# A scan's drive split over two engines, a reordered stage before it, and router matmuls inside the norm stages

## What was changed

In the stage feeding the scan, the buffers of the series for small arguments grow from two to four quarters, so that all squares are computed before the first logarithm and each ScalarE function is used in one pass. Three of the eight gate activations move to the earlier Silu work, and an Exp on two columns stands at the stage's end. The products du, of which GpSimd formed three and VectorE one, are all formed by VectorE. The order of projections, gates and step sizes on TensorE and of VectorE's pieces follows.

In the scan, VectorE forms the drive for 384 of the 512 columns of a block (both channel halves), GpSimd for the other 128, from a copy of B's row in SBUF that ScalarE makes.

The routers' matmuls move from the start of the expert stage into the norm stage before it, after each quarter's transposes.

```diff
 def norm_stage(...)
+        def route(pe, q):
+            if q == 0:
+                pe.wait_ge(router["s_r"], 16)
+            pe.wait_ge(s_out, q + 1)
+            for t in range(q * TQ, q * TQ + TQ):
+                pe.matmul(router["Rb"][:, t, :], dst_T[:, t * P:(t + 1) * P], router["R"][:], start=True, stop=True)
...
                     last.then_inc(s_T, 1)
+                    if router is not None and q >= 1:
+                        route(pe, q - 1)
+                if router is not None:
+                    route(pe, Q - 1)
 def moe_part(...), TensorE
-            pe.wait_ge(s_r, 16)
-            for t in range(NT):
-                last = pe.matmul(Rb[:, t, :], w["QT"][:, t * P:(t + 1) * P], R[:], start=True, stop=True)
-            last.then_inc(s_rm, 1)
 def ssm_in_stage(...), TensorE
                 project(2)
                 conv(1)
+                project(3)
                 pe.wait_ge(s_one, 3)
-                pe.wait_ge(s_wsum, 3)
-                pe.matmul(zb[:, 0, 0:3], ones[:], wsum[:], start=True, stop=True).then_inc(s_wm, 1)
-                project(3)
                 x_dbl(0)
+                x_dbl(1)
                 project(4)
-                pe.wait_ge(s_wr, 1)
                 step_sizes(0)
-                x_dbl(1)
+                gate(0)
                 project(5)
                 step_sizes(1)
+                gate(1)
                 x_dbl(2)
+                pe.wait_ge(s_dc, 6)
+                pe.wait_ge(s_wsum, 3)
+                pe.matmul(ub[:, 2, 0:3], ones[:], wsum[:], start=True, stop=True).then_inc(s_wm, 1)
+                gate(2)
                 step_sizes(2)
+                gate(3)
                 x_dbl(3)
+                gate(4)
                 step_sizes(3)
-                for n in range(2 * Q):
+                for n in (5, 6, 7):
                     gate(n)
 ScalarE, after silu(3, 1)
+                x_rows(2)
+                gate(2)
                 exp(0)
-                exp(1)
-                x_rows(2)
-                act.activation(v["a"][:], v["a"][:], ACT.Exp).then_inc(s_a, 1)
                 act.wait_ge(s_one, 3)
                 square(0)
-                z_parts(2)
+                exp(1)
                 x_rows(3)
                 square(1)
+                z_parts(2)
                 exp(2)
+                square(2)
                 z_parts(3)
                 exp(3)
-                log(0)
-                log(1)
-                square(2)
-                log(2)
+                act.activation(v["a"][:], v["a"][:], ACT.Exp).then_inc(s_a, 1)
                 square(3)
-                log(3)
-                for n in range(2 * Q):
-                    ...
+                for q in range(Q):
+                    log(q)
+                for n in range(3, 2 * Q):
+                    gate(n)
+                act.activation(junk[:, 0:2], cb[:], ACT.Exp)
 GpSimd
-                for q in range(Q - 1):
-                    pool.wait_ge(s_sp, q + 1)
-                    pool.tensor_tensor(v["du"][:, :, quarter(q)], v["delta"][:, :, quarter(q)],
-                                       v["u"][:, :, quarter(q)], ALU.mult)
 VectorE
                     dve.tensor_tensor(delta, delta, v["du"][:, :, quarter(q)], ALU.add).then_inc(s_sp, 1)
+                    dve.wait_ge(s_sp, q + 1)
+                    dve.tensor_tensor(v["du"][:, :, quarter(q)], delta, v["u"][:, :, quarter(q)], ALU.mult)
...
-                series(1)
-                softplus(0)
-                softplus(1)
-                series(2)
-                softplus(2)
                 series(3)
-                softplus(3)
+                for q in range(Q):
+                    softplus(q)
 def ssm_scan_stage(...)
+    DCOL = 3 * SBLK // 4
 ScalarE
+                def b_rows(i):
+                    act.wait_ge(s_bm, i + 1)
+                    wait(act, s_dp, i - 1)
+                    act.activation(bs[:, i % 2, :], Bp[:, DCOL:], ACT.Copy).then_inc(s_b, 1)
...
                     act.activation(cs[:, i % 2, :], Cp[:], ACT.Copy).then_inc(s_c, 1)
+                    if i + 2 < NSTEP:
+                        b_rows(i + 2)
 VectorE
-                    dve.wait_ge(s_bm, i + 1)
+                    dve.wait_ge(s_b, i + 1)
                     wait(dve, s_h, i - 1)
-                    dve.tensor_tensor(dB[:, i % 2], v["du"][:, :, block(k)], both(Bp[:]), ALU.mult).then_inc(s_db, 1)
+                    dve.tensor_tensor(dB[:, i % 2, :, 0:DCOL], v["du"][:, :, k * SBLK:k * SBLK + DCOL],
+                                      both(Bp[:, 0:DCOL]), ALU.mult).then_inc(s_db, 1)
...
                     dve.wait_ge(s_db, i + 1)
+                    dve.wait_ge(s_dp, i + 1)
 GpSimd
+                def drive(i):
+                    k, n = steps[i]
+                    pool.wait_ge(s_b, i + 1)
+                    wait(pool, s_h, i - 1)
+                    pool.tensor_tensor(dB[:, i % 2, :, DCOL:], v["du"][:, :, k * SBLK + DCOL:(k + 1) * SBLK],
+                                       both(bs[:, i % 2, :]), ALU.mult).then_inc(s_dp, 1)
+                drive(0)
                 for i, (k, n) in enumerate(steps):
+                    if i + 1 < NSTEP:
+                        drive(i + 1)
                     pool.wait_ge(s_c, i + 1)
```

More of the change, by code:

```diff
@@ L691, in norm_stage @@
 def norm_stage(nc, w, tag, src, rows, dst_T, gain=None, shift=None, twice=False, add=None, row_affine=None,
-               rows_out=None, rows_T=None, first=None, head=None):
+               rows_out=None, rows_T=None, first=None, head=None, router=None):
     with ExitStack() as ctx:
@@ L1009, in moe_weights @@
     s_r, s_w = sem("router"), sem("weights")
+    Rbank = ps("router_ps", [P, NQ])
+    Rb = Rbank[:, 0:NT * E8].rearrange("p (t e) -> p t e", e=E8)
     def first(sp):
@@ L1015, in first @@
                 "n d f -> d n f")).then_inc(s_w, 16)
-    return {"R": R, "W1": W1, "w_out_T": ins[f"{tag}_w_out_T"], "s_r": s_r, "s_w": s_w, "first": first}
+    return {"R": R, "Rbank": Rbank, "Rb": Rb, "W1": W1, "w_out_T": ins[f"{tag}_w_out_T"], "s_r": s_r, "s_w": s_w, "first": first}
 def token_tiles(x, q):
@@ L1035, in moe_part @@
     NW = 2 if gated else 1
-    R, W1, s_r, s_w = (pre[k] for k in ("R", "W1", "s_r", "s_w"))
+    Rbank, Rb, W1, s_w = (pre[k] for k in ("Rbank", "Rb", "W1", "s_w"))
     rows_in, rows_out = dram["moe_in"], dram["moe_out"]
@@ L1086, in head @@
         Xb = ps("rows_T_ps", [P, P])
-        Rbank = ps("router_ps", [P, NQ])
-        Rb = Rbank[:, 0:NT * E].rearrange("p (t e) -> p t e", e=E)
         tot = Rbank[:, P:2 * P]
@@ L1091, in head @@
         ids = Rbank[:, 3 * P:3 * P + 2 * NS_T]
-        s_rm, s_dve, s_exp, s_done = (sem(n) for n in ("logits", "chain", "exp", "result_stored"))
+        s_dve, s_exp, s_done = (sem(n) for n in ("chain", "exp", "result_stored"))
         s_const, s_ones, s_chosen, s_cnt, s_jv, s_rh, s_id = (
@@ L1262, in vector @@
             over = lambda v: v.rearrange("p (t o) -> p t o", o=1).to_broadcast([P, NT, E])
-            dve.wait_ge(s_rm, 1)
             link(dve.tensor_reduce(mx[:], Rb, AX.X, ALU.max))
@@ L1446, in ssm_in_stage @@
         neg = sb("neg_abs", [P, 2, T])
-        tiny = sb("tiny", [P, 2, 2, NQ])
-        mask = sb("mask", [P, 2, 2, NQ], mybir.dt.uint8)
+        tiny = sb("tiny", [P, Q, 2, NQ])
+        mask = sb("mask", [P, Q, 2, NQ], mybir.dt.uint8)
         junk = sb("abs_w", [P, FD])
@@ L1472, in seqs @@
             return x.rearrange("p (b l) -> p b l", l=L)
-        PROJ = {(1, 0): 0, (1, 1): 2, (2, 0): 0, (2, 1): 2, (3, 0): 3, (3, 1): 0}
+        ORDER = [(1, 0), (1, 1), (2, 0), (2, 1), (3, 0), (3, 1)]
+        PROJ = (0, 2, 0, 2, 0, 2)
         CONV = (1, 3)
-        ORDER = [(1, 0), (1, 1), (2, 0), (2, 1), (3, 0), (3, 1)]
+        GATE = (1, 3, 1, 3, 0, 2, 1, 3)
         with nc.Block() as block:
@@ L1484, in project @@
                     q, h = ORDER[n]
[L1485 to L1493, removed]
+                    wait(pe, s_dc, n - 1)
+                    pe.matmul(ub[:, PROJ[n], :], W[:, h * P:(h + 1) * P], w["QT"][:, quarter(q)], start=True,
                               stop=True).then_inc(s_pm, 1)
@@ L1523, in gate @@
                 def gate(n):
-                    if n == 0:
-                        pe.wait_ge(s_si, 8)
-                    wait(pe, s_g, n - 1)
+                    if n < 2:
+                        pe.wait_ge(s_si, 4)
+                    elif n in (4, 5):
+                        pe.wait_ge(s_dc, n + 1)
+                    else:
+                        pe.wait_ge(s_g, n - 1 if n < 4 else n - 3)
+                    if n == 5:
+                        pe.wait_ge(s_wr, 1)
                     m = 2 + n // Q
-                    pe.matmul(ub[:, 1 + n % 2, :], W[:, m * P:(m + 1) * P], w["QT"][:, quarter(n % Q)], start=True,
+                    pe.matmul(ub[:, GATE[n], :], W[:, m * P:(m + 1) * P], w["QT"][:, quarter(n % Q)], start=True,
                               stop=True).then_inc(s_gm, 1)
@@ L1584, in square @@
```

(83 more changed lines are left out.)

## The program it belongs to

```python
u, res = jnp.split(x @ in_proj_w.T, 2, axis=-1)
u = silu(conv(u) + conv_b)                       # 4 taps, each channel by itself
dt, Bm, Cm = jnp.split(u @ x_proj_w.T, [64, 80], axis=-1)
delta = softplus(dt @ dt_proj_w.T + dt_proj_b)
A = -jnp.exp(A_log)
h = exp(delta * A) * h + delta * Bm * u          # over 32 tokens, for 16 states and 256 channels
y = sum_over_states(h * Cm) + u * D
y = y * silu(res)
...
logits = x @ router_w.T                          # 8 experts, the best two are used
```

## Where the time went without the edit

| what | us |
|---|---|
| profiled execution, device time | 1638.67 |
| its span | 1636.9 |
| TensorE (PE) busy | 1312.6 (80%) |
| VectorE (DVE) busy | 1104.8 (67%) |
| ScalarE (ACT) busy | 868.4 (53%) |
| GpSimd (POOL) busy | 859.4 (52%) |
| stage feeding the scan: first TensorE work to VectorE's last product | 1068.6 to 1139.1 |
| scan stage, first TensorE work | 1139.4 |
| last expert stage, first TensorE work | 1472.1 |

### Its profile

One profiled execution on the slowest core, in us unless ns is written; L12 is line 12 of the kernel. 1 busy time (PEld: TensorE's weight loads), 2 busy tenths in 40 slices (PEclk: granted clock), 3 DMA queues, 4 the chain that ended last, 5 costly groups with the idle time before them and its releaser, 6 DMA issues. The chain is left out here.

```text
span 1636.9 us, 29257 instructions
## 1 busy us (share of the span) xinstructions
PE 1312.6 (80%) x8536; PEld 1071.5 (65%) x8536; DVE 1104.8 (67%) x2438; ACT 868.4 (53%) x2065; POOL 859.4 (52%) x974
## 2 busy tenths in 40 slices
PE   5999999584883599999999999784887877444995
PEld 4889988464773599999999999631232323234994
DVE  5777777644225477677667667577999996775554
ACT  4677777441332367667666667466545443660331
POOL 4454544422775366566566566322666665021773
PEclk8999999675996699999999999976989999555997
DMA  3222221223112100000000000100000001103113
GB/s 83 64 65 64 67 61 55 48 62 87 48 48 69 50 23 20 20 19 21 18 18 22 18 18 12 41 7 1 0 1 0 0 0 53 51 3 85 44 46 96
DMA packets 91851, 61.66 MB, mean 38 GB/s; under 512 B 13299, under 2 KB 85881, under 8 KB 91762
## 3 DMA queue, kind: packets, MB, share of 16 engines
q1 hardware_dynamic: 86194, 51.12, 11.4%
q0 software_dynamic: 4992, 9.32, 2.1%
q10 hardware_dynamic: 576, 0.13, 0.0%
HBM read 43.71 MB, written 17.73 MB: 38 GB/s over the span
## 5 line engine op out<-in xcount | busy, mean ns | idle before, releaser
L633 POOL TENSOR_TENSOR x_probs<-x_probs,x_recip_den 128x578 f32<-128x578 f32 (+1 forms) x192 | 213.6, 1112 | 224.5 <-DVE x_recip_den L541 224.5
L1882 POOL TENSOR_TENSOR ss_states_c<-ss_states,ss_c_rows 128x1024 f32<-128x1024 f32 x64 | 151.3, 2364 | 86.0 <-DVE ss_states L1850 77.9
L1800 PE MATMUL ss_y_ps<-ss_states_c,all_ident 128*128 128x512 f32 x256 | 135.4, 654 | 44.7 <-POOL ss_states_c L1882 35.6
L310 PE MATMUL x_probs_T_ps<-all_ident,x_probs 128*96 128x128 f32 (+2 forms) x1152 | 159.7, 275 | 11.4 <-POOL x_probs L633 4.4
L424 ACT ACTIVATE x_probs_T_hi<-x_probs_T_ps 97x768 fp32r<-97x768 f32 x128 | 103.8, 811 | 100.8 <-PE x_probs_T_ps L310 100.8
L560 DVE TENSOR_TENSOR x_probs_T_lo<-x_probs_T_ps,x_probs_T_hi 97x768 fp32r<-97x768 f32 x128 | 122.5, 957 | 47.8 <-ACT x_probs_T_hi L424 45.2
L310 PEld LDWEIGHTS x_probs_T_ps<-all_ident,x_probs 128*96 128x96 f32 (+2 forms) x1152 | 134.5, 137 | 26.2 <-issue 12.0
L1850 DVE TENSOR_TENSOR_SCAN ss_states<-ss_decay,ss_drive 128x1024 f32<-128x1024 f32 x64 | 146.0, 2282 | 0.0
L415 ACT ACTIVATE x_probs<-x_scores,x_neg_max 128x289 f32<-128x289 f32 x256 | 125.6, 499 | 5.3 <-DVE x_neg_max L534 4.0
L323 PE MATMUL x_values_ps<-x_probs_T_hi,x_ctx_rows_hi 96*128 96x256 f32 (+1 forms) x384 | 119.0, 310 | 1.2 <-DVE x_probs_T_lo L560 0.8
L275 PE MATMUL x_keys_T_ps<-all_QT,all_M 128*128 (+1 forms) x768 | 107.9, 285 | 13.0 <-PEq L735 6.6
(11 more groups left out here) (430 smaller groups left out, 3590.2 us busy)
## 6 DMA issues: line engine op xcount, KB each, us to landing
x_ctx_rows<-in_ctx SPq DMA_DIRECT2D x64, 96.0 KB
kv_a<-x_normed_rows SPq DMA_DIRECT2D x64, 96.0 KB
x_ctx_rows<-kv_a SPq DMA_DIRECT2D x64, 96.0 KB
moe1w_w_in_T<-in_moe_w_in_T SPq DMA_DIRECT2D x8, 512.0 KB, 6.6
x_ctx_rows<-in_ctx SPq DMA_DIRECT2D x64, 32.5 KB
kv_b<-x_normed_rows SPq DMA_DIRECT2D x64, 32.5 KB
x_ctx_rows<-kv_b SPq DMA_DIRECT2D x64, 32.5 KB
moe0w_w_in_T<-in_moe_w_in_T SPq DMA_DIRECT2D x8, 256.0 KB, 4.3
```

The costliest lines, as they stand in the source:

```text
L310: last = pe.transpose(Tp[0:rows[c], o // 512, o % 512:o % 512 + P], Pr[:, par(j), r, cols[c]:cols[c] + rows[c]], w["ident"][:])
L633: pool.tensor_tensor(Pr[:, par(j)], Pr[:, par(j)], RD[:, par(j), :].rearrange("p (r o) -> p r o", o=1).to_broadcast([P, 2, KEYS]), ALU.mul ...
L1800: last = pe.matmul(Yp[:, h, :], w["ident"][:], HC[:, i % 2, h, :], start=(n == 0), stop=(n == NS - 1))
L1882: pool.tensor_tensor(HC[:, i % 2], H[:, i % 2], both(cs[:, i % 2, :]), ALU.mult).then_inc(s_hc, 1)
```

## On the chip

Faster: a run takes 1.5% less time than it did.

The changed kernel takes 1615.26 us (median of four runs, 1607.32 to 1618.12), against 1638.29 us before: 23.0 us less. The ratio on record is 0.9851 with a 95% interval of 0.9829 to 0.9874; it is not the quotient of the two medians (0.9859), and by it the gain is 24.4 us, between 20.6 and 28.0 us. The profiled execution took 1617.36 us and its span is 1615.6 us, 21.3 us under the span before.

A forecast was written before the change was run, and what follows sets the result against it. The prediction took each of the three changed stretches to be bound by a serial chain. Savings of 15 us (scan), 10 us (stage before it) and 9.5 us (routers) sum to 34.5 of 1638.5 us, giving 1604 us, range 1593 to 1618.

The forecast's parts named there:

- the estimate of 0.6 to 0.75 us: In the scan, GpSimd's 256 columns of the drive take 0.6 to 0.75 us, so its work just fits the period.
- The scan's term: In the scan, the period falls from 3.53 to 3.26 us; 64 steps at 0.27 us give 17 us, counted as 15.
- GpSimd, which the prediction named: GpSimd could bound the scan: a 4.1 us period loses 36 us there, giving 1655 us; chance of a slower kernel 0.04.
- The stage's term: The stage before the scan, where VectorE ends last, was to end 10 us earlier, by laying its instructions out in order.
- three reasons: Before the scan: du on VectorE removes stretched instructions; squares before the first logarithm remove table loads and run the series earlier.
- only the last four stay exposed, with about 1.3 us: Last router: of 32 matmuls taking 6.98 us, four stay exposed, saving 5.5 us; with 4 us at the first, 9.5 us.

## Looking back

### Why the prediction was right in direction and range, and too large in size

The forecast was 1604 us, with 1593 to 1618 us as range; 1615.26 us was measured. It counted 34.5 us in three terms, 15 us for the scan, 10 us for the stage before it and 9.5 us for the routers; 23.0 us came. Each part was also made alone, and each term lies above the 95% interval of its part: 6.1 to 13.3 us, 5.1 to 9.8 us and 3.8 to 8.5 us. All three terms erred the same way, and the range held by 2.7 us, with one of the four runs (1618.12 us) above it: that the time fell inside was in part luck.

The main cause of the outcome is VectorE's share in the scan, as foreseen. VectorE alternates in the plain steps between drive (the product of du and B) and scan without a hole, and a quarter of the drive moved to GpSimd cut the drive from 1.22 to 0.95 us and the period from 3.53 to 3.25 us. With the scan's part made alone the kernel took 1625.12 us instead of 1636.64 us, 11.5 us less, which is about half of the whole gain. GpSimd's quarter takes 0.74 us, at the upper end of the estimate of 0.6 to 0.75 us.

The scan's term was mis-sized by 3.3 us. The prediction took 17 us for the steps and gave 2 us back because GpSimd is nearly full and also gates the finished blocks. From first to last scan VectorE's work fell by 15.8 us (217.89 to 202.10 us), but its idle time rose by 4.1 us (11.5 to 15.6 us), so 11.7 us are left. The views of VectorE's waits between first and last scan, before and after (engine, line, tile <- releaser: us in total, times, longest us), each with its largest line:

```profile
DVE ss_drive L1843 <- PE ss_b_ps L1783: 5.9, 5, 1.7
...
DVE ss_drive L1862 <- ACT ss_b_rows L1831: 8.0, 5, 2.3
```

The waits for B's row grew by 2.1 us, and six waits of 0.2 us for ScalarE's decay came behind them. For GpSimd, which the prediction named, VectorE waits only 0.4 us. Most of the waits for B's row stand at the boundaries between blocks, where TensorE waits for VectorE to read the old sums (9.0 us in three times before, 8.0 us after); the prediction had no term for that. GpSimd's part shows only when this wait is taken away, since its 3.1 us of work in a period of 3.25 us leave no room for the gate's product of 2.38 us. With the scan's part alone, reading the sums earlier did nothing (the scans took 217.4 us from first to last with it and without), leaving the gate's product out did nothing (217.9 us), and both together brought 214.6 us. What makes the rest of the waits stays open.

The stage's term was mis-sized by about 2 us. With this stage changed alone the kernel took 8.2 us less, and in the full change the stage is 7.5 us shorter; 10 us were forecast by laying the instructions end to end. The prediction gave three reasons: stretched instructions go, table loads go, and the series runs earlier. Two of them hold. The stretched instructions are gone: one addition of 3.23 us and two comparisons of 2.72 and 2.73 us had lost 6.1 us next to GpSimd's products, the three products that came to VectorE cost 3.7 us, and VectorE's work fell by 2.3 us. The series runs earlier, and VectorE's waiting fell by 5.2 us. But no table load was removed: there are five of 1.28 us before and after, and one only moved from the start of the scan stage into this one. And VectorE still waits for 10.1 us in the stage, 2.48 us for an early projection and 2.01 us for the first square among it.

The addition of 3.23 us agrees with a rule in the Trainium skill, SBUF — State Buffer, section "Who interferes with whom": a VectorE instruction with two SBUF inputs contends with a GpSimd instruction that reads SBUF, over a shared port pair that is an exclusive lock. The trace before shows the addition with both inputs in SBUF take 3.23 us next to a GpSimd product and 1.23 us without one. In the scan VectorE's drive takes one input from PSUM, and there its 0.95 us and GpSimd's 2.37 us overlap with neither stretched.

The step that failed most is the routers', whose matmuls moved from the start of the expert stage into the norm stage ahead of it: "only the last four stay exposed, with about 1.3 us". 9.5 us were forecast for the two routers; with them moved alone the kernel took 5.2 us less, and its trace shows 4.9 us. At the last router three things differ from the forecast. First, eight of the 16 matmuls come behind the last transposes and not four: by the order of the change a quarter's matmuls stand behind the next quarter's transposes, so two quarters come behind the last ones. Second, four matmuls cost 1.71 us there and not 1.3 us (the 6.98 us before are 32 records of 16 matmuls, so a quarter of them was 1.75 us): TensorE's granted clock is 0.50 from 1440 to 1455.5 us in the trace after, the 1.2 GHz level, as it was before. The last transposes also start 0.95 us later after VectorE's last statistics, behind an earlier quarter. Together the norm stage ends 3.5 us later after those statistics (8.47 us where it was 4.97 us). Third, the matmuls had been hiding work: ScalarE's table load of 1.28 us and GpSimd's constants for the expert stage, 3.3 us long, now cost VectorE 1.3 us. So of the 6.98 us that left the start of the expert stage 2.2 us are gained. At the first router the full change gains only 1.0 us where the routers alone gained 2.75 us: the granted clock was 1.00 over its first quarter's matmuls there (1.03 us) and 0.50 in the full change (1.71 us).

The parts alone gained 11.5, 8.2 and 5.2 us, together 24.9 us, and the full change 23.0 us: within the spread of the runs they add up. The traces show two effects between them, one each way. The first router lost 1.8 us of its gain in the full change, and the table loaded ahead in the stage took 1.4 us off the wait before the first scan, which with the scan's part alone was 1.6 us.

### What to carry to other kernels

When one engine alternates between two instructions without a hole and another has room, giving it a share of one instruction pays per step; size the share so that the second engine stays under the new period together with its rare extra work, not only with its regular one. A block boundary can hold two waits side by side, so that mending one shows nothing: look for what the next wait would be. Before work is moved off the front of a stage, count what it costs in its new place, by the order of the instructions and at the clock granted there, and list what runs beside it in the old place: what it hid comes to light.

### What the runs showed of the hardware

GpSimd's product took 0.74 us for 256 elements per partition and 2.37 us for 1024, which is 2.1 ns per element and about 0.2 us fixed. The Trainium skill, GPSIMD Engine Reference, section "3.1 Elementwise — side-by-side cycle accounting", gives 4497 ns for a two-input sum of 2048 elements, which I estimate as 2.2 ns per element; the trace agrees.

TensorE's clock fell after short gaps. In the kernel with the scan's part alone, the sums read early and the gate's product left out, TensorE waited 0.83, 0.85 and 0.94 us in three steps at a block boundary; its granted clock averaged 0.67 over the next 10 us, where it is 1.00 in the steps between boundaries, and four matmul records took 3.78 us instead of 1.98 us. The router's matmuls show what the level is worth for small ones: eight records with 8 columns each took 1.03 us where the granted clock was 1.00 and 1.71 us where it was 0.50.
